# A four-layer graph network: divided first loads, last rows in turns of eight, and a SAGE layer normalised in place in PSUM

**Trace summary.** How to read it: one execution, slowest core, us unless ns; L and a number is a source line. 1 busy time by engine, 2 the same in 40 slices (tenths; PEclk the granted TensorE clock), 3 DMA queues, 4 the chain that set the end, 5 groups by cost and what they waited for, 6 DMA issues and landing times. The chain is left out here.

```text
span 6946.9 us, 91781 instructions
## 1 busy us (share of the span) xinstructions
PE 3696.6 (53%) x18382; PEld 2712.5 (39%) x18382; DVE 5020.6 (72%) x15531; ACT 3393.1 (49%) x8205; POOL 4139.4 (60%) x3636
## 2 busy tenths in 40 slices
PE   3877788888567875664353442466975303500000
PEld 1344566666445554443232321455974202400000
DVE  5788689999856655665655665687458787877997
ACT  0022377777757765554544444576332462254333
POOL 3774488888567767776776777000733373466454
PEclk9999999999778986666555555788985555555555
DMA  4200122322244444444566565798964562454332
GB/s 163 90 0 0 38 96 95 97 97 95 84 136 159 159 143 124 122 122 130 160 155 151 169 191 167 275 337 318 319 241 151 180 211 97 140 188 139 97 96 76
DMA packets 445550, 1008.69 MB, mean 145 GB/s; under 512 B 108792, under 2 KB 113911, under 8 KB 445364
## 3 DMA queue, kind: packets, MB, share of 16 engines
q1 hardware_dynamic: 337556, 854.90, 35.3%
q0 software_dynamic: 107808, 151.92, 9.9%
HBM read 519.97 MB, written 493.63 MB: 146 GB/s over the span
## 5 line engine op out<-in xcount | busy, mean ns | idle before, releaser
L525 POOL DMA_INDIRECT xrow<-T,gidx x588 | 616.3, 1048 | 706.5 <-POOLq L548 503.2
L525 POOL DMA_INDIRECT r_X<-E,gidxb x392 | 427.8, 1091 | 151.2 <-issue 108.8
L1428 PE MATMUL r_psO<-bias_L_gnn_b_l,ones 1*128 1x512 f32 x400 | 279.9, 785 | 318.0 <-ACT r_xT L1457 318.0
L986 PE MATMUL psX<-mask,X 128*128 128x512 f32 x784 | 383.6, 613 | 103.0 <-DVE mask L1119 71.3
L1687 PE MATMUL r_psO<-bias_L_gnn_b_l,ones 1*128 1x512 f32 x200 | 203.3, 1116 | 437.7 <-ACT r_z L1725 437.4
L488 ACT ACTIVATE sd<-var,epsc 128x4 f32<-128x4 f32 (+2 forms) x500 | 149.5, 299 | 545.0 <-DVE var L506 446.8
L999 PEld LDWEIGHTS psM<-wrel,eT 128*128 128x128 f32 x3136 | 366.0, 192 | 24.7 <-issue 24.7
L999 PE MATMUL psM<-wrel,eT 128*128 128x128 f32 x3136 | 374.3, 275 | 0.0
L2359 POOL DMA_INDIRECT out_dram<-r_s_res,outidx x200 | 208.6, 1043 | 267.2 <-ACT r_s_res L493 220.7
L1050 ACT COPY eT<-psX 128x1024 f32<-128x1024 f32 x196 | 197.7, 1008 | 286.2 <-PE psM L999 165.9
L1432 PE MATMUL r_psO<-wsage,r_xT 128*128 128x128 f32 x1600 | 335.3, 330 | 0.0
(11 more groups left out here) (413 smaller groups left out, 14331.0 us busy)
## 6 DMA issues: line engine op xcount, KB each, us to landing
T<-r_lin_out SPq DMA_DIRECT2D x100, 544.0 KB
r_s_own<-T SPq DMA_DIRECT2D x150, 272.0 KB, 2.9
AS<-r_acc SPq DMA_DIRECT2D x147, 256.0 KB, 4.3
T<-n_tout SPq DMA_DIRECT2D x50, 544.0 KB, 3.7
r_lin_nodes<-T SPq DMA_DIRECT2D x50, 544.0 KB, 5.9
T<-r_s_tout SPq DMA_DIRECT2D x100, 272.0 KB, 2.1
r_fin_nodes<-T SPq DMA_DIRECT2D x50, 544.0 KB, 3.8
GS<-r_s_acc SPq DMA_DIRECT2D x98, 264.0 KB, 2.1
```

What stands on the lines that cost most here:

```text
L525: pool.indirect_dma_start(out=dst, out_offset=None, in_=table, in_offset=bass.IndirectOffsetOnAxis(ap=index, axis=0), bounds_check=last, o ...
L986: m = t.matmul(psX[:, half * 512:(half + 1) * 512], X[:, s.par * TS + k, :], mask[:, k % 2, half * 512:(half + 1) * 512], start=True, stop ...
L1428: t.matmul(ps[:, :, :], ones[0:1, :], biases[f"L1_gnn_b_l{k_}"][0:1, :, :], start=True, stop=False)
```

**Starting point.**

| what | before |
|---|---|
| median of three runs | 6,950.87 us |
| the profiled execution, its own time | 6,948.61 us |
| its span in the profile | 6,946.9 us |
| busy: TensorE, VectorE, ScalarE, GpSimd | 53%, 72%, 49%, 60% |
| granted TensorE clock, mean | 0.735 of full speed |
| 50 to 100 us (preparation): VectorE, GpSimd, TensorE busy | 38.7, 5.9, 1.4 us |
| 2,100 to 2,150 us (first SAGE layer): TensorE, VectorE, ScalarE, GpSimd busy | 37.2, 31.8, 35.4, 40.6 us |
| the same stretch: granted clock | 0.91 |
| 6,500 to 6,550 us (last stage): TensorE, VectorE, ScalarE, GpSimd busy | 0.0, 45.0, 19.5, 25.8 us |
| the same stretch: granted clock | 0.50 |

**Computes.**

```python
def _sage_layer(x, src, dst, W_l, b_l, W_r, gamma, beta):
    n = x.shape[0]
    msg = x[src]
    summed = jax.ops.segment_sum(msg, dst, num_segments=n)
    cnt = jax.ops.segment_sum(jnp.ones_like(dst, dtype=x.dtype), dst, num_segments=n)
    agg = summed / jnp.maximum(cnt, 1.0)[:, None]
    out = agg @ W_l.T + b_l + x @ W_r.T
    mu = jnp.mean(out, axis=-1, keepdims=True)
    var = jnp.var(out, axis=-1, keepdims=True)
    out = (out - mu) * jax.lax.rsqrt(var + LN_EPS) * gamma + beta
    return jax.nn.relu(out)
...
# third of three attention layers (one head), and its layer norm
    z = jax.ops.segment_sum(p, dst, num_segments=N)
    alpha = p / (z[dst] + 1e-16)
    msg = h[src] * alpha[:, :, None]
    out = jax.ops.segment_sum(msg, dst, num_segments=N)
    out = out.reshape(N, H * C) if concat else out.mean(axis=1)
    return out + b
...
    return (h - mu) * jax.lax.rsqrt(var + LN_EPS) * gamma + beta
...
edge_index = jnp.stack([src, dst])
x = _layernorm(x + _L0_gnn_ref(x, edge_index, edge_type_8, ...), axis=-1)
x = _layernorm(x + _L1_gnn_ref(x, edge_index, ...), axis=-1)
x = _layernorm(x + _L2_gnn_ref(x, src, dst, edge_weight), axis=-1)
x = _layernorm(x + _L3_gnn_ref(x, edge_index, ...), axis=-1)
return x
```

**Patch.** The first loads are divided: the edge lists stay with the SyncE queue and count on four semaphores of their own, with `dst` and its neighbours first, the weights and parameter rows go to ScalarE's queue, and the two lists that the sort reads are loaded here as well. VectorE's preparation waits for `dst` alone at first.

In the first SAGE layer ScalarE normalises each bank of four tiles in place in PSUM, VectorE multiplies by gamma in place in PSUM and adds beta on the way to SBUF, and a bank is free for new products when beta has been added; the parts are ordered anew on all engines.

The last stage runs 25 turns of eight tiles. ScalarE weights the edges; one instruction per tile joins own share and sum; the division is left out of the rows and its square enters the variance as a term of epsilon; TensorE adds the residual rows, beta and the scaled rows up in PSUM.

```diff
...
                 def _(sp):
-                    sp.wait_ge(s_set, 6)
+                    def ld(done, dst, src, **kw):
+                        sp.dma_start(dst, src, **kw).then_inc(done, 16)
+
+                    def edge_list(done, buf, name):
+                        ld(done, buf[0:P - 1, 0:EPP], a[name][0:(P - 1) * EPP].rearrange("(p t) -> p t", t=EPP))
+                        ld(done, buf[P - 1:P, 0:LASTN], a[name][(P - 1) * EPP:E].rearrange("(p t) -> p t", p=1))
+
+                    sp.wait_ge(s_set, 3)
+                    edge_list(s_dst, dsti, "dst")
+                    ld(s_dst, previ[1:P, :], a["dst"][EPP - 1:E].rearrange("(p t) -> p t", p=1)[:, 0:1 + EPP * (P - 2):EPP].rearrange("p t -> t p"), allow_slow_non_contiguous=True)
+                    ld(s_dst, nexti[0:P - 1, :], a["dst"][EPP:E].rearrange("(p t) -> p t", p=1)[:, 0:1 + EPP * (P - 2):EPP].rearrange("p t -> t p"), allow_slow_non_contiguous=True)
+                    sp.wait_ge(s_set, 4)
+                    edge_list(s_typ, typi, "edge_type_8")
+                    sp.wait_ge(s_set, 8)
+                    for buf, name in ((weight, "edge_weight"), (srcidx, "src"), (keyi, "src"), (desti, "dst")):
+                        edge_list(s_edge, buf, name)
+
+                    sp.wait_ge(s_iota, 1)
+                    sp.dma_start(row_of_node.rearrange("(p t) o -> p (t o)", p=P), nodeid[:, :]).then_inc(s_map, 16)
+
+
+                @block.gpsimd
+                def _(pool):
+                    nc.gpsimd.iota(nodeid[:, :], [[1, NPAD // P]], base=0, channel_multiplier=NPAD // P).then_inc(s_iota, 1)
...
+                @block.scalar
+                def _(act):
                     n = 0
                     def ld(dst, src, **kw):
                         nonlocal n
-                        sp.dma_start(dst, src, **kw).then_inc(s_ld, 16)
+                        act.dma_start(dst, src, **kw).then_inc(s_ld, 16)
                         n += 1
-                    for buf, name in ((dsti, "dst"), (srcidx, "src"), (typi, "edge_type_8")):
-                        ld(buf[0:P - 1, 0:EPP], a[name][0:(P - 1) * EPP].rearrange("(p t) -> p t", t=EPP))
-                        ld(buf[P - 1:P, 0:LASTN], a[name][(P - 1) * EPP:E].rearrange("(p t) -> p t", p=1))
-                    ld(weight[0:P - 1, 0:EPP], a["edge_weight"][0:(P - 1) * EPP].rearrange("(p t) -> p t", t=EPP))
-                    ld(weight[P - 1:P, 0:LASTN], a["edge_weight"][(P - 1) * EPP:E].rearrange("(p t) -> p t", p=1))
-
...
                     dve.wait_ge(s_iota, 9)
-
-                    ch.link(v.memset(amat[:, :, :], 0.0))
...
+                    dve.wait_ge(s_dst, 64)
                     ch.link(v.tensor_copy(d[:, :], dsti[:, 0:EPP]))
-                    ch.link(v.tensor_copy(typ[:, :], typi[:, :]))
...
-                    dve.wait_ge(s_wt, 3)
+                    dve.wait_ge(s_ends, 1)
...
+                    dve.wait_ge(s_typ, 32)
+                    ch.link(v.tensor_copy(typ[:, :], typi[:, :]))
                     for r in range(R):
...
+                    dve.wait_ge(s_ld, PREP_LOADS)
+                    for k in range(2):
+                        for l in range(2):
+                            ch.mark(v.tensor_scalar(amat[:, k, l * H:(l + 1) * H], heads[:, :], avec[:, 2 * k + l:2 * k + l + 1], None, ALU.mult))
+                    ch.mark(v.tensor_copy(amat[:, 2, 0:1], avec[:, 4:5]))
+                    ch.link(v.tensor_copy(amat[:, 2, H:H + 1], avec[:, 5:6]))
+                    dve.sem_inc(s_am, 1)
                     dve.wait_ge(s_cross, 1)
...
+                    dve.wait_ge(s_edge, 128)
...
-        def ln_factors(dve, ch, s, k, tiles, s_std, s_norm, s_used):
+        def ln_factors(dve, ch, s, k, tiles, s_std, s_norm, s_used, uses=1):
 
             v, tt = nc.vector, slice(0, tiles)
             ch.begin(s)
             dve.wait_ge(s_std, s.n + 1)
-            wait(dve, s_used, s.n)
+            wait(dve, s_used, s.n * uses)
...
-                    sp.wait_ge(s_set, 2)
-                    for buf, name in ((keyi, "src"), (desti, "dst")):
-                        sp.dma_start(buf[0:P - 1, :], a[name][0:(P - 1) * EPP].rearrange("(p t) -> p t", t=EPP)).then_inc(s_ld, 16)
-                        sp.dma_start(buf[P - 1:P, 0:E - (P - 1) * EPP], a[name][(P - 1) * EPP:E].rearrange("(p t) -> p t", p=1)).then_inc(s_ld, 16)
-
-                    sp.wait_ge(s_set, 3)
+                    sp.wait_ge(s_set, 1)
...
-                    v.memset(keyi[:, :], PAD_KEY).then_inc(s_set, 1)
-                    v.memset(desti[:, :], 0).then_inc(s_set, 1)
                     v.memset(zeros[:, :, :], 0.0).then_inc(s_set, 1)
                     v.memset(noslot[:, :], NSLOT).then_inc(s_set, 1)
...
-                        pipelined(sp, [(keep, 1), (store, -3), (load_old, 0), (load, 3)] if k_ else [(keep, 1), (store, -3), (load, 3)], ends=4)
+                        pipelined(sp, [(keep, 1), (store, -3), (load_old, 0), (load, 3)] if k_ else [(keep, 1), (load, 3), (store, -2)], ends=4)
...
                                 g, ps = ORDER[q], psO[s.par][q]
                                 pe.wait_ge(s_ev, s.n * TQ + (q + 1 if g else TQ))
-                                wait(pe, s_app1, s.n - 1)
+                                if k_:
+                                    wait(pe, s_app1, s.n - 1)
+                                else:
+                                    wait(pe, s_scaled, s.n * NQ + q + 1 - 2 * NQ)
                                 t.matmul(ps[:, :, :], ones[0:1, :], biases[f"L1_gnn_b_l{k_}"][0:1, :, :], start=True, stop=False)
                                 for j in range(TS):
...
-                            pipelined(pe, [(carry, 2), (transposes(0), 1), (transposes(1), 1), (products(0), 1), (transposes(2), 1), (products(1), 1),
-                                           (transposes(3), 1), (products(2), 1)], ends=4)
+                            pipelined(pe, [(carry, 2), (transposes(2), 1), (products(0), 1), (transposes(3), 1), (products(1), 1), (transposes(0), 2),
+                                           (transposes(1), 2), (products(2), 1)], ends=4)
...
+                        def norm_in_place(q):
+                            def part(s):
+                                if q == 0:
+                                    act.wait_ge(s_norm1, s.n + 1)
+                                for j in range(TS):
+                                    i = ORDER[q] * TS + j
+                                    m = sc.activation(psO[s.par][q][:, j, :], psO[s.par][q][:, j, :], ACT.Identity, bias=nmr[:, 0, i:i + 1], scale=rstd[:, 0, i:i + 1])
+                                m.then_inc(s_app1, 1)
+                            return part
+
                         def second_std(s):
                             deviate(act, s, 1, 0, s_var2, s_std2, NT)
...
-                            pipelined(act, [(evacuate(0), 1), (evacuate(1), 1), (finish, -2), (evacuate(2), 1), (first_std, 0), (weigh, 3), (evacuate(3), 1), (first_norm, 0)], ends=4)
+                            pipelined(act, [(finish, -2), (norm_in_place(0), 0), (evacuate(3), 1), (norm_in_place(1), 0), (evacuate(0), 2), (weigh, 3), (evacuate(1), 2),
+                                            (norm_in_place(2), 0), (evacuate(2), 2), (first_std, 1)], ends=4)
...
+                        def measure(q):
+                            def part(s):
+                                g = ORDER[q]
+                                dve.wait_ge(s_out, s.n * NQ + q + 1)
+                                for j in range(TS):
+                                    v.bn_stats(st2[:, 0, g * TS + j, :], psO[s.par][q][:, j, :]).then_inc(s_meas, 1)
+                                if q == NQ - 1:
+                                    ch1.begin(s)
+                                    dve.wait_ge(s_meas, s.n * NT + NT)
+                                    ln_moments(ch1, 0, NT, s_var1)
+                            return part
+
+                        def stretch(q):
+                            def part(s):
+                                ps = psO[s.par][q][:, :, :]
+                                dve.wait_ge(s_app1, s.n * NQ + q + 1)
+                                v.tensor_tensor(ps, ps, spread(rows["L1_gnn_gamma0"], TS), ALU.mult).then_inc(s_str, 1)
+                            return part
+
+                        def move(q):
+                            def part(s):
+                                g = ORDER[q]
+                                if q == 0:
+                                    wait(dve, s_res, s.n - 1)
+                                dve.wait_ge(s_str, s.n * NQ + q + 1)
+                                v.tensor_tensor(z[s.par][:, g * TS:(g + 1) * TS, :], psO[s.par][q][:, :, :], spread(rows["L1_gnn_beta0"], TS), ALU.add).then_inc(s_scaled, 1)
+                            return part
+
                         def first_factors(s):
-                            ln_factors(dve, ch1b, s, 0, NT, s_std1, s_norm1, s_app1)
...
```

(142 more changed lines are left out.)

236 lines of the change are left out of this document (125 added, 111 removed).

**Forecast.** The prediction took VectorE to bound the last stage, GpSimd the first SAGE layer, and waits for loads the preparation. Its terms, 140 + 85 + 37 = 262 us, gave 6,690 us, range 6,620 to 6,785 us.

**Outcome.** The changed kernel takes 6,602.70 us, the median of four runs from 6,595.99 to 6,609.27 us, against 6,948.70 us before (four runs beside it).

A forecast was written before the change was run, and what follows sets the result against it.

The forecast's parts named there:

- That VectorE binds the last stage: Last stage: VectorE works without pause, about 10.4 us per four tiles; TensorE, ScalarE and scatters stay under its 14 us.
- The size of the last stage, 140 us: Last stage: 155 us less VectorE work over 25 turns, 15 us given back by a longer ramp, net 140 us.
- 155 us of VectorE work: Last stage: fewer small operations, a turn of eight tiles loses about 6.3 us of VectorE, 25 turns 155 us.
- 15 us for a longer ramp: Last stage: a longer ramp gives back 15 us of the saving.
- The price of the addition of the residual rows, 1.11 us: Last stage before: the x3 addition over 512 columns costs VectorE 1.11 us, five other passes about 0.69 us each.
- That GpSimd binds the first SAGE layer, and that VectorE's passes over SBUF lengthen its transfers: First SAGE layer: GpSimd nearly saturated; transfers take 1.27 to 1.30 us, against 1.04 in the last stage, from sharing SBUF.
- The size of the SAGE layer, 85 us: First SAGE layer: turn falls from 12.9 to about 11.2 us, kept there by TensorE and ScalarE; 50 turns give 85 us.
- The strongest way to a slower kernel: First SAGE layer: banks held longer make turns serial, about 17.5 us (+230); last rows gain 30; 7,114 us; slower: chance 0.03.
- The prediction's other fear: Last stage, within the slower case: TensorE's added matmuls bind at half clock, so the last rows gain only 30 us.
- Preparation, 37 us: Preparation and sort: dst loads first, VectorE starts at about 11 us, the sort's 9.8 us wait goes; 37 us together.

**Why the prediction was right in direction and too small in size.**

The main cause of the 346 us is that VectorE, which sets the pace of the last stage, lost 178 us of its work there (463.7 to 285.2 us busy), and with it the stage became 190 us shorter. The second is that GpSimd, which sets the pace of the first SAGE layer, is no longer held up by VectorE's long passes: 127 us. The earlier start of preparation and sort gives 41 us.

**That VectorE binds the last stage: right.** With beta and residual put back on VectorE, in two passes of 61.2 us together, the stage grew by 57 us, though TensorE lost all its new wide matmuls.

**The size of the last stage, 140 us: too small, and this was the step with the largest error.** It was the sum of 155 us of VectorE work less 15 us for a longer ramp; the stage became 190 us shorter. The wide passes were priced well: 124 us forecast, 128 us in the traces (227.5 to 99.1 us). The small instructions on four or eight columns were taken at 34 us without a price of their own; they fell by 61 us (134.1 to 72.7 us), because 425 of them did the work of 800 and their time hardly depends on the columns: one of them takes 162 ns on four and 169 ns on eight. The loss of 15 us for the ramp, for which the prediction names no row, did not come; outside its work VectorE even stood still 12 us less (78.0 to 66.3 us). These two terms are the step that failed. With the new arithmetic in turns of four the stage took 82 us more than in turns of eight, so the width of the turn alone is worth that: 59 us of VectorE's busy time and 23 us of its idle time.

**The price of the addition of the residual rows, 1.11 us: a mean of two cases.** Alone it took 0.69 us, and 1.74 us when GpSimd's product of the edge weights began beside it. The sum was not spoiled, since both the addition and the product went away. But the price belongs to the pair: with the product alone moved to ScalarE in the kernel before, all additions took 0.69 us and the kernel gained 29 us.

**That GpSimd binds the first SAGE layer, and that VectorE's passes over SBUF lengthen its transfers: right.** Transfers that began under a pass of 1,536 columns took 2.17 us and ended 0.85 to 0.91 us behind it; the others took 1.01 us. With the new order but the passes in SBUF again, the kernel took 6,701.1 instead of 6,602.7 us, and GpSimd was busy or issuing all the time. The Trainium skill says, under "SBUF — State Buffer", section "Who interferes with whom", that a VectorE instruction with two SBUF inputs contends with a GpSimd instruction that reads SBUF, and that one with at most one, outside the two-port modes, does not. The trace agrees with it: in this kernel an indirect transfer takes its offsets from SBUF, and with one input in PSUM the 116 transfers that began under a pass from 2,000 to 2,400 us took 1.01 us like all others, 1.16 us at most.

**The size of the SAGE layer, 85 us: too small.** The prediction let TensorE and ScalarE, each near 10 us a turn, hold the turn at 11.2 us. They did not: 38 turns took 400 us, 10.5 us each, and GpSimd was busy or issuing for 398 of them. The turn came down to the eight transfers.

**The strongest way to a slower kernel: wrong here, but real.** It feared that banks held until the second pass would make the layer serial, with turns of 17.5 us. With the data in PSUM and nearly the old order of turns that is what happened: 17 us a turn, 7,172.7 us, 223 us slower than before, with TensorE waiting for banks. The new order is what avoids it. The prediction's other fear, that TensorE's new matmuls at half clock bind the last stage, did not come: TensorE was busy for 187 of 250 us there, at a mean granted clock of 0.64 of full speed. The gain of the SAGE layer belongs to neither half alone: the order without PSUM made the layer 31 us shorter, PSUM without the order 218 us longer, both together 127 us shorter.

**Preparation, 37 us: right.** It is 26.5 us in the preparation and 14.2 us in the sort; over four traces each, with the old and the new first loads, the sort's mean differs by 9.6 us, close to the 9.8 us that it waited for its loads. VectorE starts at 14.0 instead of 39.2 us, three us later than assumed.

**What to carry to other kernels.**

When GpSimd's indirect transfers set the pace, look at the single ones, not at their mean: those that began under a long VectorE pass with two SBUF inputs ended only behind it here, after 2.17 instead of 1.01 us. Cutting the passes in three in the kernel before changed no layout and made the SAGE layer 80 us shorter, of the 127 us that the rebuilt layer gave. Reading one input from PSUM removed the wait but held the bank longer, which only the new order of turns made good. And when VectorE binds, price its small instructions by their number: the same work once a turn on eight columns instead of four took nearly the same time (169 and 162 ns).

**What the runs showed of the hardware that was not expected.**

In the new SAGE layer TensorE is busy for 92 to 94 of 100 us, and the granted clock shows in the layer's time. Busy times from 2,000 to 2,200 us, in the kernel with turns of four in the last stage (first) and in the changed kernel; the columns are PE, PEld, DVE, ACT and POOL busy, granted clock, DMA share, GB/s:

```profile
2000.00:2100.00 100.00, 93.97 (x434) 64.19 (x433) 68.94 (x235) 74.95 (x182) 73.54 (x73) 0.78 0.50 171
2100.00:2200.00 100.00, 98.67 (x489) 66.93 (x490) 77.19 (x267) 80.81 (x195) 64.79 (x65) 0.84 0.56 186
```

```profile
2000.00:2100.00 100.00, 94.23 (x513) 64.38 (x511) 80.70 (x275) 87.06 (x210) 76.82 (x77) 0.93 0.58 197
2100.00:2200.00 100.00, 91.72 (x483) 62.85 (x483) 75.31 (x260) 80.53 (x196) 76.03 (x77) 0.90 0.55 186
```

At a mean clock of 0.78 to 0.84 of full speed (its two levels are 1.2 and 2.4 GHz) TensorE is busy for 94 to 99 of 100 us, and GpSimd makes 73 and 65 transfers in 100 us; at 0.90 to 0.93 it makes 77. Both kernels have the same code there. In the first, the clock stood at 0.50, the 1.2 GHz level, from 2,060 to 2,128 us, after 100 us at a mean of 0.98 with TensorE busy for 91 of them. TensorE was busy for all of these 68 us, and from 2,060 to 2,160 us GpSimd waited 21 us for VectorE's sums. In the changed kernel the clock was at 0.95 in the same 68 us, with TensorE busy for 64, and GpSimd waited 1.4 us for the sums from 2,000 to 2,200 us. This is where the 21 us come from by which the layer took longer in the kernel with turns of four (579.2 instead of 558.4 us). The four runs of the changed kernel lie 13 us apart, as do those of the kernel before; those of three variants of it lie 20 to 46 us apart, and no run shows whether the clock is the reason.
